# Cross-attention and expert FFN on 8 cores: loads, projections and value matmuls reordered

**Profile.** The page is one execution under the profiler, slowest core; times in us unless marked ns, Lnnn a source line. Parts: engine busy times, 40 slices in busy tenths (PEclk is TensorE's granted clock), DMA queues, the critical chain, the costliest instruction groups (busy, mean ns, idle before and its releaser), DMA issues.

```text
span 64.6 us, 1108 instructions; the slowest of 8 cores (60.2 to 64.6 us)
## 1 busy us (share of the span) xinstructions
PE 52.4 (81%) x344; PEld 36.1 (56%) x344; DVE 35.9 (56%) x97; ACT 37.7 (58%) x152; POOL 17.3 (27%) x43
## 2 busy tenths in 40 slices
PE   5904999964999998987889397988956999999850
PEld 5803791533977672363474253544423998999640
DVE  3850036467309666457874958788886041527730
ACT  0621143598800979659960799999999701133910
POOL 6982000478363008609510100101010000240000
PEclk9999999995555555579999999999999965557999
DMA  0968250014343434000000000000000000000002
GB/s 0 187 75 260 34 188 0 0 41 100 103 109 94 110 93 96 0 0 0 0 5 0 0 0 0 0 10 0 0 0 0 0 0 0 0 0 0 10 22 59
DMA packets 2517, 2.58 MB, mean 40 GB/s; under 512 B 456, under 2 KB 2000, under 8 KB 2512
## 3 DMA queue, kind: packets, MB, share of 16 engines
q1 hardware_dynamic: 1936, 2.05, 11.9%
q10 hardware_dynamic: 576, 0.46, 4.2%
HBM read 1.20 MB, written 0.13 MB: 21 GB/s over the span
## 4 chain that ended last, share of the span: by engine, by line
PE 47%; ACT 21%; DVE 9%; issue 7%; DMA 6%; POOL 4%; SPq 1%; POOLq 0%; ACTq 0%
ACT expd L532 19%; PE scores L623 8%; DMA wq_rows<-query_in 6%; DVE neg_max L394 5%; PE sums_odd L597 3%; PE scores L562 3%; PE o_acc L638 3%; PE scores L586 3%; POOL q_block L277 2%; PE scores L748 2%; PE sums_even L575 2%; PE scores L710 2%; PE o_acc L684 2%; PE o_acc L720 2%; PE sums_odd L720 2%
## 5 line engine op out<-in xcount | busy, mean ns | idle before, releaser
L532 ACT ACTIVATE expd<-scores,neg_max 128x256 f32<-128x256 f32 x64 | 27.7, 607 | 8.3 <-DVE v_ones L371 3.1
L394 DVE TENSOR_REDUCE neg_max<-scores 128x2 f32<-128x512 f32 x32 | 21.5, 681 | 11.6 <-PE scores L623 11.5
L532 ACT ACTIVATION_READ_ACCUMULATOR expd<-scores,neg_max 128x1 f32 x64 | 18.1, 312 | 0.0
L623 PE MATMUL scores<-q_block,k_rows 128*128 128x256 f32 x48 | 11.5, 348 | 2.0 <-ACT expd L532 1.9
L623 PEld LDWEIGHTS scores<-q_block,k_rows 128*128 128x128 f32 x48 | 7.8, 217 | 8.9 <-issue 8.9
L638 PE MATMUL o_acc<-expd,v_hat 128*32 128x256 f32 x120 | 10.1, 422 | 1.6 <-POOL v_hat L286 1.6
L286 POOL TENSOR_TENSOR v_hat<-v_ones,recip_sum 128x72 f32<-128x72 f32 x7 | 2.2, 312 | 20.6 <-DVE recip_sum L377 20.6
L623 PE MATMUL scores<-q_rows,k_rows 32*128 32x256 f32 x16 | 5.4, 430 | 0.7 <-DVE q_nat L366 0.7
L562 PE MATMUL scores<-const-bfloat16-1.0 128*128 128x128 bf16 x38 | 5.0, 310 | 0.8 <-PEq L788 0.8
L623 PEld LDWEIGHTS scores<-q_rows,k_rows 32*128 32x128 f32 x16 | 3.4, 260 | 3.8 <-issue 2.4
L277 POOL CAST q_block<-q_rows 32x256 fp32r<-32x256 f32 x12 | 4.7, 393 | 2.1 <-DMA q_rows<-q_nat_parts 1.4
(11 more groups left out here) (139 smaller groups left out, 76.9 us busy)
## 6 DMA issues: line engine op xcount, KB each, us to landing
k_rows<-k_nat_parts SPq DMA_DIRECT2D x12, 64.0 KB, 2.1
q_rows<-q_nat_parts SPq DMA_DIRECT2D x6, 64.0 KB, 2.1
ffn_pack<-ffn_in SPq DMA_DIRECT2D x1, 337.0 KB, 3.0
key_pack<-key_in ACTq DMA_DIRECT2D x1, 193.0 KB, 4.2
natural_pack<-natural_in SPq DMA_DIRECT2D x1, 192.0 KB, 5.0
x_t<-x_t_in SPq DMA_DIRECT2D x1, 128.0 KB, 4.5
key_pack<-key_in ACTq DMA_DIRECT2D x1, 128.0 KB, 4.9
x_sb<-x SPq DMA_DIRECT2D x1, 64.0 KB, 2.2
```

Of the source, the lines that this page charges most:

```text
L394: dve.tensor_reduce(neg_max[:, m * PAIR:(m + 1) * PAIR], S[m % RING][:, :].rearrange("p (b n) -> p b n", b=PAIR), AX.X, ALU.max, negate=Tr ...
L532: act.activation(expd[:, u, :], S[m % RING][:, b * N:(b + 1) * N], ACT.Exp, bias=neg_max[:, u:u + 1], scale=1.0, accum_out=sums(m, b)).the ...
L623: ins = pe.matmul(S[m % RING][:, b * N:(b + 1) * N], k, q, start=True, stop=True)
```

**Timings so far.**

| what | value |
|---|---|
| time, median of 3 runs | 68.13 us (66.35 to 68.47) |
| the profiled execution, its own time | 66.87 us |
| its span on the slowest core (all cores 60.2 to 64.6) | 64.6 us |
| TensorE matmul busy | 52.4 us (81%) |
| ScalarE busy | 37.7 us (58%) |
| VectorE busy | 35.9 us (56%) |
| GpSimd busy | 17.3 us (27%) |
| mean granted TensorE clock of the slowest core | 0.842 |
| chain that ended last, by engine | PE 47%, ACT 21%, DVE 9%, issue 7%, DMA 6%, POOL 4% |

**Computes.**

```python
def _L0_xattn_ref(q, k, v, Wq, Wk, Wv, Wo):   # q: layernorm(x) 256x128; k = v = ctx 512x128; 16 heads of 8
    scale = Dm ** (-0.5)
    qh, kh, vh = heads(q @ Wq.T), heads(k @ Wk.T), heads(v @ Wv.T)
    attn = jnp.einsum('bhnc,bhlc->bhnl', qh * scale, kh)
    attn = jax.nn.softmax(attn, axis=2)                       # over the queries
    attn = attn / jnp.sum(attn, axis=-1, keepdims=True)       # then over the keys
    out = jnp.einsum('bhnl,bhlc->bhnc', attn, vh)
    return out.transpose(0, 2, 1, 3).reshape(Bq, Nq, Dm) @ Wo.T

def _L0_ffn_ref(x, Wg, ln_scale, ln_bias, W1, b1, W2, b2):    # 8 experts, hidden 32, the top one is taken
    top1 = jnp.argmax(xt @ Wg.T, axis=-1)
    y = sum((top1 == e) * (gelu((xhat * s_e + b_e) @ W1[e] + b1[e]) @ W2[e] + b2[e]) for e in range(8))

x = x + _L0_xattn_ref(_layernorm(x), ctx, ctx, Wq, Wk, Wv, Wo)
x = x + _L0_ffn_ref(_layernorm(x), ...)
```

**Change tried.**

- Loads: x comes in one transfer, and x transposed is made on TensorE and copied by ScalarE instead of loaded; the first rows of Wq and Wk and the first keys come in one transfer; the natural weights hold a second block of Wq rows (group 1) and are loaded after x; the FFN pack also waits for them.
- TensorE has 26 instead of 22 warm-up matmuls and 4 more after the transposition.
- Group 1's Q is projected from its own rows of Wq, so its `q_rows` are made on chip and not spread by DMA.
- The spread scale is copied to SBUF by ScalarE; V goes to bank `o_acc`; the second key half is brought up one bank earlier; ScalarE's waits for `v_copied` and `hid_bias_ready` go.
- The FFN's first layer gets a turn of its own in the ring of score banks (number 18), and all later banks shift by one (`R` and `slot`).
- GpSimd weighs half 1 and half 2 earlier.
- The last group's second key block is added in `o_acc` like the rest, strip by strip, and turned at the end.

```diff
-WARMUPS = 22
+WARMUPS = 26
+BUSY = {"x_t": 4, "scores": 4, "o_n": 2, "o_t": 2, "x2_t": 2, "gelu": 2}
+FIRST_LAYER = 18
+        def slot(m):
+            return S[(m + (m >= FIRST_LAYER)) % RING]
+        w_bank = S[FIRST_LAYER % RING]
+        R = [S[(k + 1) % RING] for k in range(RING)]
...
         def _(sp):
-            sp.dma_start(x_sb[:, 0, :], x[:, 0, :]).then_inc(s["x0_loaded"], 16)
-            sp.dma_start(wq_rows[:, :], query_in).then_inc(s["queries_loaded"], 16)
-            sp.dma_start(x_t[:, :], x_t_in).then_inc(s["x_t_loaded"], 16)
+            sp.dma_start(x_sb[:, :, :], x).then_inc(s["x_loaded"], 16)
+            sp.wait_ge(s["x_loaded"], 16)
             sp.dma_start(natural_pack[:, :], natural_in).then_inc(s["natural_loaded"], 16)
-            sp.wait_ge(s["keys_b_loaded"], 16)
+            sp.wait_ge(s["keys_loaded"], 16)
+            sp.wait_ge(s["natural_loaded"], 16)
             sp.dma_start(ffn_pack[:, :], ffn_in).then_inc(s["ffn_loaded"], 16)
-                for part in range(PARTS):
+                for part in range(PARTS if i > 1 else 0):
                     sp.wait_ge(s[("q_nat_hi_ready", "q_nat_lo_ready")[part]], 1)
...
         def _(pool):
             pool.tensor_copy(k_nat_parts[:, 0, :], k_nat[:, :]).then_inc(s["k_nat_hi_ready"], 1)
+            pool.wait_ge(s["q1_scaled_ready"], 1)
+            pool.tensor_copy(q1_hi[:, :], q1_scaled[:, :]).then_inc(s["q1_hi_ready"], 1)
...
+            pool.wait_ge(s["q1_ready"], 1)
             mask_queries(1)
             pool.wait_ge(s["v_copied"], 1)
...
             weigh_half(0)
+            pool.tensor_copy(q_nat_parts[:, 0, :], q_nat[:, :]).then_inc(s["q_nat_hi_ready"], 1)
+            pool.tensor_tensor(q_nat_parts[:, 1, :], q_nat[:, :], q_nat_parts[:, 0, :].bitcast(F32),
+                               ALU.subtract).then_inc(s["q_nat_lo_ready"], 1)
+            pool.memset(q_block[:, 2, :, :].bitcast(F32), 0.0).then_inc(s["block_zeroed"], 1)
+            weigh_half(1)
+            pool.wait_ge(s["q_rows_2"], 16 * PARTS)
             mask_queries(2)
+            weigh_half(2)
             pool.wait_ge(s["ffn_loaded"], 16)
             pool.tensor_tensor(w1_scaled[:, :, :], w1, ...)
-            weigh_half(1)
             pool.tensor_tensor(w1_bias[:, :, :], w1, ...)
             mask_queries(3)
-            for h in range(HALVES, SHARED):
+            for h in range(HALVES + 1, SHARED):
                 weigh_half(h)
...
         def _(dve):
+            first_k(0, O)
             dve.wait_ge(s["q_raw_ready"], 1)
...
+            def later_q():
+                dve.wait_ge(s["later_q_projected"], 1)
+                dve.wait_ge(s["spread_ready"], NB)
+                dve.tensor_tensor(q1_scaled[:, :], O[:, 0:N], spread[:, :], ALU.mult).then_inc(s["q1_scaled_ready"], 1)
+                dve.tensor_tensor(q_nat[:, :], O[:, N:2 * N], spread[:, :], ALU.mult).then_inc(s["q_nat_ready"], 1)
+            def rows_of_q1():
+                dve.wait_ge(s["q1_hi_ready"], 1)
+                dve.scalar_tensor_tensor(q_rows[:, 1, :], q1_hi[:, :].bitcast(F32), rest_of_q, q1_scaled[:, :],
+                                         ALU.mult, ALU.add).then_inc(s["q1_ready"], 1)
-            jobs = {1: (natural_q,), 2: (lambda: first_k(1, X[1]),), 4: (copy_v,), 18: (copy_w1,), 30: (copy_packed,)}
+            jobs = {0: (later_q,), 1: (lambda: first_k(1, X[1]),), 2: (rows_of_q1,), 4: (copy_v,), 18: (copy_w1,), 30: (copy_packed,)}
...
-            dve.wait_ge(s["o3_done"], 1)
-            dve.tensor_copy(o3_sb[:, :], O[:, 0:N]).then_inc(s["o3_copied"], 1)
             weigh_values(2, 1, 2, 1, last_sum[:, 0:1])
             weigh_values(3, 1, 3, 1, last_sum[:, 1:2])
+            dve.wait_ge(s["o3_done"], 1)
+            for t in range(NB):
+                dve.tensor_copy(o3_sb[:, cols], O[:, cols]).then_inc(s["o3_copied"], 1)
...
         def _(act):
+            for t in range(NB):
+                act.wait_ge(s["x_turned"], t + 1)
+                act.activation(x_t[:, t * P:(t + 1) * P], S[1 + t][:, 0:P], ACT.Copy).then_inc(s["x_t_ready"], 1)
...
+            act.activation(wq_c[:, P:3 * P], S[1][:, 0:2 * P], ACT.Copy).then_inc(s["later_wq_ready"], 1)
+            for t in range(NB):
+                act.activation(spread[:, cols], spread_bank(t)[:, 0:P], ACT.Copy).then_inc(s["spread_ready"], 1)
...
                 if n == PAIR:
-                    copy_natural_q()
-                if n == 2 * PAIR:
                     copy_more_k()
-                if n == HALF:
-                    act.wait_ge(s["v_copied"], 1)
-                if n == PAIR * HALF * PAIR:
-                    act.wait_ge(s["hid_bias_ready"], 1)
...
         def _(pe):
             keep_busy(S[0], WARMUPS)
+            for t in range(NB):
+                pe.transpose(S[1 + t][:, 0:P], x_sb[:, t, :], ident[:, :]).then_inc(s["x_turned"], 1)
+            keep_busy(S[0], BUSY["x_t"])
             (centring of the first rows of Wq)
+            project_first_k(0, O)
+            pe.wait_ge(s["x_t_ready"], NB)
             pe.matmul(X[0][:, 0:N], wq_c[:, 0:P], x_t[:, :], start=True, stop=True).then_inc(s["q_projected"], 1)
-            pe.wait_ge(s["keys_a_loaded"], 16)
-            project_first_k(0, O)
...
-            pe.matmul(S[1][:, 0:P], centre[:, :], wq_t, start=True, stop=True).then_inc(s["wq_nat_centred"], 1)
+            pe.matmul(S[1][:, 0:2 * P], centre[:, :], later_wq, start=True, stop=True).then_inc(s["later_wq_centred"], 1)
+            def project_later_q():
+                for g in range(2):
+                    ins = pe.matmul(O[:, g * N:(g + 1) * N], wq_c[:, (1 + g) * P:(2 + g) * P], x_t[:, :], ...)
             def project_v():
-                pe.wait_ge(s["k_ready"], 2)
+                pe.wait_ge(s["q1_scaled_ready"], 1)
+                pe.wait_ge(s["q_nat_ready"], 1)
                 for l in range(LB):
-                    ins = pe.matmul(X[1][:, l * P:(l + 1) * P], ctx_t[:, l * P:(l + 1) * P], wv_t, start=True, stop=True)
+                    ins = pe.matmul(O[:, l * P:(l + 1) * P], ctx_t[:, l * P:(l + 1) * P], wv_t, start=True, stop=True)
...
             def first_layer():
-                pe.wait_ge(s["recip_ready"], 3)
-                pe.matmul(X[0][:, 0:E * H], centre[:, :], w1_scaled[:, :, :].rearrange("p e h -> p (e h)"),
+                pe.wait_ge(s["exps_done"], PAIR * (FIRST_LAYER - RING + 1))
+                pe.matmul(w_bank[:, 0:E * H], centre[:, :], w1_scaled[:, :, :].rearrange("p e h -> p (e h)"),
...
-            values(SHARED, 0).then_inc(s["o3_done"], 1)
-            for t in range(NB):
-                pe.matmul((X[1], O)[t][:, 0:P], o3_sb[:, t * P:(t + 1) * P], ident[:, :], start=True, stop=False, ...)
-            def last_values(j):
-                for t in range(NB):
-                    ins = pe.matmul((X[1], O)[t][:, j * ROWS:j * ROWS + C + 1], expd[:, u, t * P:(t + 1) * P],
-                                    v_hat[:, u, 0:C + 1], start=False, stop=(j == STRIPS - 1), ...)
+            values(SHARED, 0)
             pe.wait_ge(s["last_v_hat_ready"], 2)
-            last_values(0)
-            last_values(1)
+            values(SHARED, 1, range(PAIR))
...
+            for j in range(PAIR, STRIPS):
+                pe.wait_ge(s["last_v_hat_ready"], j + 1)
+                ins = values(SHARED, 1, (j,))
+            ins.then_inc(s["o3_done"], 1)
+            for t in range(NB):
+                pe.wait_ge(s["o3_copied"], t + 1)
+                pe.transpose((X[1], X[0])[t][:, 0:P], o3_sb[:, t * P:(t + 1) * P], ident[:, :]).then_inc(
+                    s["o3_turned"], 1)
             pe.wait_ge(s["exps_done"], UNITS)
             for t in range(NB):
-                pe.matmul(S[t][:, 0:P], x_sb[:, t, :], ident[:, :], start=True, stop=False, skip_group_check=True)
+                pe.matmul(R[t][:, 0:P], x_sb[:, t, :], ident[:, :], start=True, stop=False, skip_group_check=True)
```

More of the change, by code:

```diff
@@ L70, in cross_attention_moe @@
         x_sb = sb("x_sb", [P, NB, D])
-        key_pack = sb("key_pack", [P, KEY_COLS])
-        wq_rows = sb("wq_rows", [P, P])
-        natural_pack = sb("natural_pack", [P, 3 * P])
+        head_pack = sb("head_pack", [P, HEAD_COLS])
+        natural_pack = sb("natural_pack", [P, 4 * P])
         ffn_pack = sb("ffn_pack", [P, FFN_COLS])
         b2_sb = sb("b2_sb", [E, D])
[L76 to L79, removed]
+        wq_rows = head_pack[:, 0:P]
+        wk_rows = head_pack[:, P:2 * P]
+        rest_of_k = head_pack[:, 2 * P:2 * P + 1]
+        rest_of_q = head_pack[:, 2 * P + 1:2 * P + 2]
+        ctx_t = head_pack[:, 2 * P + PARTS:]
         wk_t = natural_pack[:, 0:P]
         wv_t = natural_pack[:, P:2 * P]
-        wq_t = natural_pack[:, 2 * P:3 * P]
+        later_wq = natural_pack[:, 2 * P:4 * P]
         w1 = ffn_pack[:, 0:E * H].rearrange("p (e h) -> p e h", e=E)
@@ L110, in cross_attention_moe @@
         x_t = sb("x_t", [P, N])
-        wq_c = sb("wq_c", [P, 2 * P])
+        wq_c = sb("wq_c", [P, 3 * P])
```

(63 more changed lines are left out.)

128 lines of the change are left out of this document (50 added, 78 removed).

**Outcome.** New time over old: 0.9625, so faster.

The kernel after takes 63.73 us (median of 4 runs, 62.96 to 64.69) against 67.24 us of the kernel before on the same chip (66.08 to 68.47). The ratio is 0.9625, with a 95% interval of 0.9535 to 0.9716: faster. The medians are of all runs, while the ratio takes only the runs in which no die was slowed by a lower clock (63.7 against 66.2 us). The forecast was 64.2 us. The profiled execution took 63.69 us; its slowest core spans 61.8 us, its fastest 56.2 us.

The account below looks back on a forecast made before the run. ScalarE's back-to-back exponentials from about 36 to 49 us were the bound, so time could come only before and behind them. 1.9 + 1.2 + 0.4 + 1.2 - 0.9 = 3.8 us took 68.1 to 64.3, stated as 64.2 us, range 61.0 to 67.0.

Parts of the forecast that it names:

- the start: V's matmuls ahead of the exponentials: an earlier free bank, filling a TensorE wait, no ScalarE wait for the copy; 1.9 us gain.
- ScalarE's exponentials: From about 36 to 49 us they run back to back and the change makes none shorter; no gain there.
- GpSimd's order: Weighting of half 1 before group 2's masks and the FFN pack's load, shortening TensorE's 1.6 us wait; 1.2 us gain.
- The FFN layer's own slot: First FFN layer: ScalarE need not wait for the copies of 0.34 us and their neighbours; 0.4 us gain.
- The tail behind the exponentials: Few wide value matmuls, one final transposition, the 0.39 us copy moved, matmuls on x during VectorE's division; 1.2 us gain.
- The head: Beginning of the kernel: the same bytes and one load fewer, so a change near zero.
- the added projection and copies: Late second Q projection, wider centring, three more ScalarE copies, second key half ahead of second bank's exponentials; 0.9 us loss.
- The clock: TensorE, granted 0.50 from 16 to 25 us: if the denser start keeps full clock, the time is near 61 us.
- The way to the other side: TensorE limits at half clock from 16 to 27 us, added work lengthening or hastening it; 68.3 us, no separate chance given.

Follow-up runs that it names:

- fewer fillers: The kernel after with 22 instead of 26 warm-up matmuls and none behind the transposition of x; 64.75 us, ratio 0.9695 to the kernel before.

**Why the forecast of the time held, and four of its steps did not.**

The forecast said 64.2 us, 3.8 us less than the 68.1 us it started from. Measured were 63.7 us, 3.5 us less than before by medians, and about 2.5 us less by the ratio, 0.9625 (0.9535 to 0.9716). That the total is so close is luck in part: terms that were too small and a loss that was not seen cancel, and the time it started from was 0.9 us above the 67.2 us measured beside the kernel after.

The main cause of the gain is the start: V projected without waiting for the second key half, into a bank that is free, and that half finished one bank earlier. With these two put back alone, and with them ScalarE's wait for the copied values, the kernel took 67.0 us, a ratio of 1.002 (0.993 to 1.011) to the kernel before, so all of the gain hangs on them. That does not make them the only source: in that kernel the first exponential still starts 2.1 us earlier than in the kernel before and the part behind the last one is still 1.4 us shorter (medians of eight cores), but what lies between takes longer, and the last exponential of its slowest core ends at 52.8 us, against 49.7 us in the kernel after. No run made these moves alone on the kernel before. The mechanism was forecast; the size was not, 3.3 us instead of 1.9. The missing part fits the clock, which no run separated here: with the old order TensorE is idle 1.8 us ahead of V, and the clock falls at 13.9 to 16.7 us in seven of eight cores instead of 16.5 to 26.3 us.

The main cause of why it is no more is one wait of 2.0 us. At exponential 31 (of 64, numbered from 0) the slowest core is 5.3 us ahead of the kernel before, at the end of the last one 0.1 us. In between GpSimd makes the two products for the FFN's first layer only after the weights of half 2, which wait for row sums; TensorE has that layer in front of the next scores and stands idle. Then the clock falls to 1.2 GHz for up to 13.7 us, and TensorE, nearly full, sets the pace: 16 exponentials take 9.7 us (40 to 56) instead of 6.5 us. With the products made ahead of those weights the kernel took 58.4 us, ratio 0.863 (0.837 to 0.889), 5.4 us less. With the wait kept but filled with 16 idle matmuls it took 60.3 us. So of these 5.4 us about 3.4 us are the clock and 2.0 us the wait by the medians, or 4.2 and 1.2 us when each is set against the kernel before beside it. In the kernel before ScalarE waited 2.7 us for the same layer, ahead of exponential 32, so against that kernel the wait alone loses nothing and the clock behind it does. Another 1.3 us is no part of this: from exponential 36 to the end of the last one seven of eight cores with the filled wait, and all eight with the products made early, take 13.4 to 13.5 us at full clock, where the kernel before takes 12.1 to 12.2. In every core of the seven kernels that start from the change, the changed kernel and its six variants, ScalarE idles 0.9 to 1.0 us ahead of exponentials 58 and 59 together, and in the kernel before not at all. Which part of the change brought that was not tried. The Trainium skill's advice to run matmuls back to back because TensorE's power follows its use (page "Perfetto Trace Analysis", section "Matmul Optimizations") holds here for a pause of 2.0 us.

Point by point:

- ScalarE's exponentials were taken to run back to back from about 36 us to the last one, after the change as before: failed. They did so as long as the scores lay ready in the ring; in the kernel after ScalarE idles 8.7 us in all on the slowest core, every bit for maxima, and 7.1 us of that is from exponential 36 on. The bound moved to TensorE.
- GpSimd's order, 1.2 us: failed. It was taken out of 1.6 us that TensorE waits for weights, but only 0.7 us of those are for half 1. Half 1's weights do come earlier, and the products behind them come later. With the old order put back the kernel took 62.8 us, 0.9 us less.
- The FFN layer's own slot, 0.4 us: failed. Before, ScalarE waited 2.7 us for this layer's result at exponential 32; after, it waits 2.8 us for scores behind the layer at exponential 36. The wait changed its name. The row of 0.34 us that the forecast used was the copy, not the idle time around it.
- The tail behind the exponentials, 1.2 us: right mechanism, wrong size. It is 0.8 us at full clock (12.9 us with the old tail put back, 12.1 us with the new), and 0.2 us against the kernel before itself (12.3 us in its three cores at full clock). In the slowest core it is 2.7 us, since half clock no longer lies in it, and that is not the new tail's doing: with the old tail put back all cores are at full clock there too, until 2.3 us before the end. What took the half clock out of the tail stays open.
- The head was put near zero: failed, the first exponential starts at 10.0 us instead of 12.5 us (medians of eight cores), net of the added projection and copies for which 0.9 us were taken off. TensorE waited 0.5 us for the copied weights ahead of Q; in the new order the first K projection stands there. How the rest divides between that and the loads was not tried apart, and no run priced the added work by itself.
- The clock was named as the range, with 61 us if it held. It held in no core, but the two kernels above show how much hangs on it.
- The way to the other side, a longer or earlier half clock through added work, did not come: with the added work the clock fell at 16.5 to 26.3 us, in the kernel before at 14.4 to 17.1 us, and with a pause ahead of V it came earlier than without.

**What to carry to other kernels.**

Before moving an operation earlier in an in-order queue, list what it pushes later, and look at which engine has *that* next in its own queue: here 1.2 us of GpSimd work placed behind a late wait cost 5.4 us, most of it clock. A short pause of TensorE costs more than itself when the clock falls after it, so test a suspected pause twice: once removed, once filled with idle matmuls; the two together split the wait from the clock. And follow the lead of the new kernel over the old one through the span by equal milestones, since a final gain of 2.8 us can hide a larger one. Take several, and look for a wait next to each: here the lead read at exponential 32, right behind a wait of the old kernel, is 8.2 us, and one exponential earlier 5.3 us.

**What the hardware showed.**

- In all eight kernels and on all cores the granted clock was at one of two levels, 1.0 or 0.5 of 2.4 GHz. The Trainium skill reports the same two levels for the clock records of three kernels (page "TensorE: Matmul & The Clock Gate", section "What's actually happening").
- In the kernel after, TensorE paused for 1.6 to 2.0 us at the first layer in every core. One core was at half clock already; in the seven others the clock fell within 2 us behind the pause. In the three variants that kept this pause (the old K and V order, fewer fillers, the old tail) 17 more cores were at full clock at the pause, and the clock of all 17 fell about 2 us behind it or sooner. With the pause filled to 1.1 us or less, one of eight fell; with the pause gone, none of eight.
- The return to full clock is not quick: TensorE was busy 4.50 and 4.57 of 5 us in two stretches at 0.50 and got full clock back only at 43.5 us, 13.7 us after the fall. Other cores got it back after 3.4 us.
- Cores with the same program differ by several us through this. In one execution of the kernel after two cores start their first exponential at 11.7 and 11.6 us and span 58.3 and 61.8 us, with 6.8 and 17.1 us of half clock before the last exponential ends. The other difference is the head: the first exponential starts at 9.3 to 11.7 us. A core that held full clock throughout, with the W1 products made early, spans 52.9 us.
